# A bounds-checked gather that skips the edges outside a step's node tile

### What does this kernel compute?

```python
# layer L0_gnn (4 heads of 32)
h = (x @ W).reshape(n, h_, c_)
e = jax.nn.leaky_relu(a_src[src] + a_dst[dst], NEG_SLOPE)
m = jax.ops.segment_max(e, dst, num_segments=n)
e = jnp.exp(e - m[dst])
denom = jax.ops.segment_sum(e, dst, num_segments=n)
alpha = e / (denom[dst] + 1e-16)
out = jax.ops.segment_sum(h[src] * alpha[:, :, None], dst, num_segments=n)
...
# layer L1_gnn (one head of 256)
scores = h_src @ a_s + h_tgt @ a_t
mx = jnp.maximum(jax.ops.segment_max(scores, tgt, num_segments=N), -1000000000.0)
ex = jnp.exp(scores - mx[tgt])
se = jax.ops.segment_sum(ex, tgt, num_segments=N)
attn_weights = ex / (se[tgt] + 1e-10)
agg = jax.ops.segment_sum(h_src * attn_weights[:, None], tgt, num_segments=N)
```

### Which lines change?

Every place outside its step's node tile, from step 64 on (the steps of the first two groups are left as they were), gets 12,544 (`NPAD`) added to its source index, and each gather is given the bound 12,543 and told that an index beyond it is no error: its row is not copied. The buffers keep there what an earlier group left.

```diff
+        foreign = sb("foreign", [P, KC, P])
+        later = sb("later", [P, KC])
...
+                    v.tensor_scalar(later[:, :], step[:, :], float(2 * G), float(NPAD), ALU.is_ge, ALU.mult)
                     dve.wait_ge(place_made, 1)
+                    chain(v.tensor_scalar(foreign[:, :, :], local[:, :, :], 0.0, float(P - 1), ALU.max, ALU.min))
+                    chain(v.tensor_tensor(foreign[:, :, :], foreign[:, :, :], local[:, :, :], ALU.not_equal))
+                    chain(v.tensor_tensor(foreign[:, :, :], foreign[:, :, :], spread(later[:, :], P), ALU.mult))
+                    chain(v.tensor_tensor(src_f[:, :, :], src_f[:, :, :], foreign[:, :, :], ALU.add))
...
                         nc.gpsimd.indirect_dma_start(rows[:, p, s, :], None, table,
-                                                     bass.IndirectOffsetOnAxis(ap=src_now[:, p, s:s + 1], axis=0)).then_inc(gathered[p], 16)
+                                                     bass.IndirectOffsetOnAxis(ap=src_now[:, p, s:s + 1], axis=0),
+                                                     bounds_check=NPAD - 1, oob_is_err=False).then_inc(gathered[p], 16)
```

### What did one profiled run look like?

How to read it: one execution, slowest core, us unless ns; L and a number is a source line. 1 busy time by engine, 2 the same in 40 slices (tenths; PEclk the granted TensorE clock), 3 DMA queues, 4 the chain that set the end, 5 groups by cost and what they waited for, 6 DMA issues and landing times. The chain is left out here.

```text
span 7156.8 us, 105011 instructions
## 1 busy us (share of the span) xinstructions
PE 4883.5 (68%) x22295; PEld 3542.3 (49%) x22296; DVE 4477.2 (63%) x16263; ACT 2379.9 (33%) x5008; POOL 3888.5 (54%) x3787
## 2 busy tenths in 40 slices
PE   6577777777677468866756666666666644379999
PEld 5455545555455345545534334343433433368888
DVE  5567677676776767655556666666666665544444
ACT  4333333333333124423333333232332324422222
POOL 0677777777777200001127777777777745524444
PEclk8555555555555689978877777777777765589999
DMA  4222222222222431214433333433333336444444
GB/s 123 74 59 57 58 59 57 59 58 57 59 58 55 127 97 69 73 44 143 139 111 107 106 107 107 107 107 107 107 106 107 106 99 209 160 85 67 67 68 63
DMA packets 469842, 648.87 MB, mean 91 GB/s; under 512 B 115396, under 2 KB 354693, under 8 KB 469413
## 3 DMA queue, kind: packets, MB, share of 16 engines
q0 software_dynamic: 173680, 387.99, 23.0%
q1 hardware_dynamic: 295837, 257.99, 11.8%
HBM read 497.89 MB, written 147.77 MB: 90 GB/s over the span
## 5 line engine op out<-in xcount | busy, mean ns | idle before, releaser
L696 POOL DMA_INDIRECT ea_rows<-a_table,ea_src_now x1664 | 1608.9, 967 | 653.5 <-issue 469.3
L696 POOL DMA_INDIRECT eb_rows<-b_table,eb_src_now x1664 | 1599.8, 961 | 566.5 <-issue 476.4
L943 PE MATMUL bank<-ea_msg,ea_hot 128*128 128x136 f32 x3328 | 1136.7, 497 | 85.8 <-DVE ea_msg L820 83.7
L943 PE MATMUL bank<-eb_rows,eb_hot 128*128 128x257 f32 x3328 | 1072.7, 459 | 83.4 <-DVE eb_hot L824 82.1
L943 PEld LDWEIGHTS bank<-ea_msg,ea_hot 128*128 128x128 f32 x3328 | 883.5, 331 | 206.4 <-issue 104.0
L842 DVE TENSOR_TENSOR b_sums<-b_sums,bank 128x257 f32 x1664 | 704.3, 423 | 254.9 <-PE bank L943 186.6
L842 DVE TENSOR_TENSOR a_sums<-a_sums,bank 128x136 f32 x1664 | 490.0, 294 | 392.6 <-PE bank L943 347.9
L943 PEld LDWEIGHTS bank<-eb_rows,eb_hot 128*128 128x128 f32 x3328 | 585.6, 213 | 271.9 <-issue 112.5
L2098 POOL DMA_INDIRECT out<-ex_y,ex_token x212 | 350.8, 1655 | 525.1 <-DVE ex_y L2192 508.9
L1551 POOL TENSOR_TENSOR x_hp<-x_hp,hp_b_out 128x1792 f32<-128x1792 f32 x14 | 55.4, 3956 | 1036.8 <-DMA x_hp<-x 1036.8
L824 DVE TENSOR_SCALAR eb_hot<-ramp_row,eb_place,eb_weight 128x128 f32<-128x128 f32 x1664 | 564.9, 362 | 22.6 <-ACT eb_weight L866 22.6
(11 more groups left out here) (493 smaller groups left out, 8258.7 us busy)
## 6 DMA issues: line engine op xcount, KB each, us to landing
ex_xs<-routed SPq DMA_DIRECT2D x212, 129.5 KB, 2.0
ea_rows<-a_table,ea_src_now POOLq DMA_INDIRECT x1664
eb_rows<-b_table,eb_src_now POOLq DMA_INDIRECT x1664
swt<-st_swt SPq DMA_DIRECT2D x14, 1792.0 KB, 6.5
hp_swt<-swt SPq DMA_DIRECT2D x14, 1792.0 KB, 12.0
b_table<-hp_rows SPq DMA_DIRECT2D x14, 903.0 KB, 6.3
fr_h<-b_table SPq DMA_DIRECT2D x14, 903.0 KB
x_gp<-x SPq DMA_DIRECT2D x14, 896.0 KB, 5.3
```

What stands on the lines that cost most here:

```text
L696: nc.gpsimd.indirect_dma_start(rows[:, p, s, :], None, table, bass.IndirectOffsetOnAxis(ap=src_now[:, p, s:s + 1], axis=0)).then_inc(gathe ...
L943: nc.tensor.matmul(ring[k % Q][:, 0:width], hot[:, k // Q % 2, k % Q, :], rhs, start=True, stop=True).then_inc(summed, 1)
```

### How long did it take before?

| what | before |
|---|---|
| time, median of 3 runs | 7160.22 us (7159.63 to 7163.59) |
| profiled execution, its own time | 7159.01 us |
| its span | 7156.8 us |
| busy: PE, DVE, POOL, ACT | 68%, 63%, 54%, 33% |
| DMA queue of GpSimd | 173,680 packets, 387.99 MB, 23.0% of 16 engines' span |
| POOL scatter of 128 rows, `routed<-fr_xn`, L1762, x196 | mean 1035 ns |
| first edge stage, its gathers' first and last start | 200.8 to 2315.6 us |
| PE, DVE, POOL busy of the 1800 us from 500 to 2300 us | 1310, 1255, 1369 us |

### Did it help?

The edit cost 2.5% of the run time.

The changed kernel takes 7336.06 us (7331.76 to 7338.29, 4 runs) against 7159.93 us (7154.94 to 7163.59, 4 runs): 1.0246 times as long, 95% interval 1.0228 to 1.0263, or 176 us more. The direction had been forecast, the size not: 7245 us had been named.

The account below looks back on a forecast made before the run. The prediction took GpSimd's stream of gathers to bound the kernel where the change acts. It summed 7160 + 83 (bounded gathers) + 2 (VectorE's passes) = 7245 us, range 7100 to 7480 us, with slower at 0.58.

Parts of the forecast that it names:

- GpSimd's stream of gathers bounds both stages: Edge stages: gathers run back to back with 0.30 us gaps; in the first, 1,664 gathers of 967 ns make 2108 us.
- A faster gather could give back 228 us in the second stage and at most 23 us in the first: VectorE's waits at z for gathers, some 228 us and at most about 23, are all a faster gather can return.
- The register that carries the bound is free: GpSimd's sequencer: instructions between two gathers are hidden, so the bound's register should add no time.
- The bound costs 25 ns a gather, a third of what a scatter takes over a gather: Both edge stages' gathers: a third of the scatter's some 70 ns more, 25 ns x 3,328 = 83 us added.
- The strongest way to the other side: Gathers: 7 skipped rows at 7.6 ns save 53 ns each, 111 us in all, giving 7049 us; faster had chance 0.22.
- The other rival: Gathers: all indices checked at once and skipping saves nothing, time within a few us; same had chance 0.2.
- The bytes are not on the path: GpSimd's queue, busy 23%: the removed bytes, 6% of places, do not matter; GpSimd's time building 128 descriptors does.
- VectorE's added passes cost 2 us: Four passes over 13 x 128 columns, run once, 5 us each at most, much hidden in the projection: 2 us more.

### Why the kernel got slower, and why the prediction missed the size

The main cause: each of the 3,328 gathers of the two edge stages takes 52 ns longer in the median (952 to 1004 ns, 957 to 1009 ns) once it has a bound, and both stages run at the pace of GpSimd's gathers. On average it is 56 and 51 ns, 178 us in all, against 176 us measured. With the bound put on the old gathers and nothing else changed, no row skipped, the kernel took 7339.5 us against 7160.5 us before and 7336.1 us with the whole change.

- *GpSimd's stream of gathers bounds both stages.* Right, in the first stage with little to spare. GpSimd's gaps between gathers were 0.30 us before and after, whether a wait on TensorE stood in them or not; in 1,800 us of the first stage its 1,369 us of work and 431 us of such gaps fill the whole stretch. With the bound, the first stage's gathers span 94 us more and the second's 84 us more, and the idle time of VectorE ahead of z, its first use of the gathered rows, grew by 187 us (256 to 443 us). With gathers of 64 rows in place of 128, 41 and 46 ns shorter in the median, the kernel took 98 us less. The Trainium skill, "Perfetto Trace Analysis", section "Identifying the Most-Contended Engine", takes the engine with the highest occupancy for the bottleneck, and judges TensorE by the FLOPs it reaches and by how long its weight loads are busy, not by its busy matmuls. The trace of the first stage agrees: GpSimd was busy for 1,369 of those 1,800 us, VectorE for 1,255, the weight loads for 934. Over the whole span the order is another (VectorE 63%, GpSimd 54%, weight loads 49%), and TensorE's matmuls come close in the first stage (1,310 us); the constant gap is what shows that GpSimd is full.
- *A faster gather could give back 228 us in the second stage and at most 23 us in the first.* The idle time was put under the wrong stage in small part: by stretches of the trace it is 222 and 34 us. As far as it was tried, the step is borne out: with the gathers of 64 rows the second stage took 80 us less, about as much as its gathers did (77 us), and the first 20 us less, though its gathers had become 63 us shorter in sum.
- *The register that carries the bound is free.* Right. A 29 ns move stands ahead of every bounded gather; with the bound held in one register it is gone, and gathers (1004 and 1009 ns) and time (7336.9 us) stay.
- *The bound costs 25 ns a gather, a third of what a scatter takes over a gather.* This step failed. No row of the kernel before priced a bounded gather. The scatter of 128 rows has no bound either (1035 ns on average, against 967 ns for a gather), so a third of that difference was a guess. Measured are 52 ns in the median and 56 and 51 ns on average, twice as much. 3,328 x 25 ns = 83 us became 178 us, and that is the whole miss: 7245 us forecast, 7336 us measured, inside the range of 7100 to 7480 us.
- *The strongest way to the other side: skipped rows save 7.6 ns each.* It did not happen, and its price was wrong twice. With half its rows left out of the instruction a gather of 952 ns took 41 ns less, 0.64 ns a row; drawn on in a straight line, which is an estimate from two sizes, some 870 ns do not depend on the number of rows. And a skipped row saves not even 0.64 ns, for with half of all rows skipped a gather took the same 1004 ns and the kernel 7336.0 us. The division of a duration by its rows was the mistake: it takes a fixed cost for one per row. The other rival, a time within a few us because skipping saves nothing, was right on the skipping and wrong on the bound.
- *The bytes are not on the path.* Right: those of GpSimd's queue fell from 368.6 MB in the changed kernel to 219.5 MB with half of the rows skipped, and the time did not move (7336.1 and 7336.0 us). The Trainium skill, "Perfetto Trace Analysis", section "DMA Instruction — SWDGE (GPSIMD)", has it that the profiler ends such an instruction "when the last DSP finishes generating descriptors", and not when the data has moved. The trace agrees: with 149 MB less to move, the 1004 ns stayed where they were.
- *VectorE's added passes cost 2 us.* Not resolved. They are 6.9 us of VectorE's time, once (1.0 and three times 1.9 us, and 0.2 us). The first gather of the first stage starts at 204.7 us with them, and between 198.6 and 203.4 us in the six kernels without, which differ among themselves by almost 5 us; with a fifth pass, in the kernel with half of the rows skipped, it starts at 210.9 us. So they may cost a few us at that place, but the kernel with the bound alone was no faster than the full change.

What inside GpSimd makes the 52 ns was not taken apart. It depends neither on how many indices lie beyond the bound (none, 7.5 a gather, or half and more of them) nor on the register move, and it rises to 65 ns in the median when an index beyond is to be an error. Why the average rose by 56 ns in the first stage, and the median by 52 ns, is open too.

### What carries over to other kernels?

Where an engine runs one kind of instruction back to back with a constant gap, each nanosecond on that instruction counts as often as it runs: 52 ns became 2.5% here. Leaving rows out of a gather by a bound brought nothing here, though the bytes fell: the cost was GpSimd's instruction, and the bound made each one dearer whether a row was skipped or not. Before dividing a duration by its rows, look for the same instruction at another size.

### What was not expected of the hardware?

- A gather of 128 rows by indirect DMA takes 952 ns of GpSimd with rows of 528 bytes and 957 ns with rows of 1,032 bytes; one of 64 rows takes 911 ns with either. That is 0.64 and 0.72 ns a row, and by a straight line through both sizes (an estimate) some 865 to 870 ns besides.
- A bound adds 52 ns to the median, a bound that reports errors 65 ns, with no index beyond it in either case.
- Skipping rows leaves the packet count of GpSimd's queue as it was: 173,680 with none, with 12,455 a stage and with about half of the rows skipped, while the bytes fell from 387.99 to 368.56 and 219.45 MB. With gathers of 64 rows it was 148,080.
